# Down product with the high and low parts of Wo streamed as 512 columns

### What is the reference?

```python
x = x + einsum('bij,bjk->bik', T[steps - 1], x)           # 8 batches of 256 x 256

def gated_ffn(x, wi0, wi1, wo):                            # 256 -> 1024 -> 256
    return (gelu(x @ wi0) * (x @ wi1)) @ wo

share  = gated_ffn(x, sWi0, sWi1, sWo)                     # one shared network
expert = gated_ffn(x, Wi0[label], Wi1[label], Wo[label])   # one of 3 drawn labels
gate_in = concatenate([expert[:, 0], share[:, 0]])         # row 0 of each batch
w = softmax(relu(gate_in @ g0) @ g1)
x = x + expert * w[0] + share * w[1]
```

### What was edited?

The three passes of a 128-row slice f become two matmuls. The product's high part is loaded once and Wo's high and low parts, which lie next to each other in the stream, pass as 512 columns into the two halves of a bank; the product's low part with Wo's high part is added onto the second half. So each of the four down products has a bank of its own in two halves, and VectorE adds both halves, scaled: eight additions for a batch instead of four. The row for the gate is copied in two parts and added on VectorE. `front` has no bank of its own any more and shares that of the expert's second product. To make room, `T_sb` lies on `h_blocks`, and `z_terms` is one row of 512.

```diff
-        T_sb = sb("T_sb", [P, SC, S])
+        T_sb = h_blocks[:, :, :, :, :].rearrange("p (a b) c s r -> p a (b c s r)", a=SC)
-        z_terms = sb("z_terms", [P, DC, 2 * D])
+        z_terms = sb("z_terms", [P, 2 * D])
-        down = [ps(f"down{c}", [P, 2, D]) for c in range(SC)]
-        front = ps("front", [P, SC, D])
-        spare = ps("spare", [P, SC, D])
+        down = [[ps(f"down{net}_{c}", [P, 2, D]) for c in range(SC)] for net in ("shared", "expert")]
+        front = down[EXPERT][1]
...
+                act.wait_ge(down_shared_ready[0], b + 1)
+                wait(act, row_done, b)
+                nc.scalar.copy(gate_parts[0:1, 1], down[SHARED][0][0:1, :, :]).then_inc(shared_row_done, 1)
                 act.wait_ge(down_ready[0], b + 1)
-                nc.scalar.copy(gate_row[0:1, :], down[0][0:1, :, :].rearrange("p a d -> p (a d)")
-                               ).then_inc(row_done, 1)
+                nc.scalar.copy(gate_parts[0:1, 0], down[EXPERT][0][0:1, :, :]).then_inc(expert_row_done, 1)
...
+            def add_scaled(dst, product, net_weight, onto):
+                return nc.vector.scalar_tensor_tensor(out=dst, in0=product, scalar=wgt[:, net_weight:net_weight + 1],
+                                                      in1=onto, op0=ALU.mult, op1=ALU.add)
...
+                dve.wait_ge(shared_row_done, b + 1)
+                dve.wait_ge(expert_row_done, b + 1)
+                wait(dve, gate_in_ready, b)
+                nc.vector.tensor_tensor(gate_row[0:1], gate_parts[0:1, :, 0, :], gate_parts[0:1, :, 1, :], ALU.add
+                                        ).then_inc(row_done, 1)
                 dve.wait_ge(gate_in_ready, b + 1)
...
                 for c in range(SC):
+                    dve.wait_ge(down_shared_ready[c], b + 1)
+                    add_scaled(sum_hi[:, c, :], down[SHARED][c][:, 0, :], 1, h_keep[:, c, :]
+                               ).then_inc(shared_hi_added, 1)
+                for c in range(SC):
+                    dve.wait_ge(shared_hi_added, SC * b + c + 1)
+                    add_scaled(sum_shared[:, c, :], down[SHARED][c][:, 1, :], 1, sum_hi[:, c, :]
+                               ).then_inc(shared_added, 1)
+                for c in range(SC):
                     dve.wait_ge(down_ready[c], b + 1)
-                    nc.vector.scalar_tensor_tensor(out=part[:, c, :], in0=down[c][:, 0, :], scalar=wgt[:, 0:1],
-                                                   in1=h_keep[:, c, :], op0=ALU.mult, op1=ALU.add
-                                                   ).then_inc(part_done, 1)
-                for c in range(SC):
+                    dve.wait_ge(shared_added, SC * b + c + 1)
+                    add_scaled(sum_hi[:, c, :], down[EXPERT][c][:, 0, :], 0, sum_shared[:, c, :]
+                               ).then_inc(part_done, 1)
                     dve.wait_ge(part_done, SC * b + c + 1)
                     wait(dve, out_stored[c], 16 * b)
-                    nc.vector.scalar_tensor_tensor(out=out_sb[:, c, :], in0=down[c][:, 1, :], scalar=wgt[:, 1:2],
-                                                   in1=part[:, c, :], op0=ALU.mult, op1=ALU.add
-                                                   ).then_inc(final_done[c], 1)
+                    add_scaled(out_sb[:, c, :], down[EXPERT][c][:, 1, :], 0, sum_hi[:, c, :]
+                               ).then_inc(final_done[c], 1)
...
             def down_chunk(c, net):
-                col = {EXPERT: 0, SHARED: 1}[net]
-                terms = [(f, l, r) for f in range(FC) for l, r in PASSES]
-                for i, (f, l, r) in enumerate(terms):
-                    last = nc.tensor.matmul(down[c][:, col, :], prod_split[:, net, l, f, c * P:(c + 1) * P],
-                                            wo_split[:, net, r, f, :], start=i == 0, stop=i == len(terms) - 1)
+                for f in range(FC):
+                    rows = slice(c * P, (c + 1) * P)
+                    nc.tensor.matmul(down[net][c][:, :, :], prod_split[:, net, HI, f, rows], wo_split[:, net, :, f, :],
+                                     start=f == 0, stop=False, skip_group_check=True)
+                    last = nc.tensor.matmul(down[net][c][:, 1, :], prod_split[:, net, LO, f, rows],
+                                            wo_split[:, net, HI, f, :], start=False, stop=f == FC - 1,
+                                            skip_group_check=True)
                 return last
...
+                if kind != "last":
+                    pe.wait_ge(h_done, b + 2)
                 down_chunk(1, EXPERT).then_inc(down_ready[1], 1)
```

More of the change, by code:

```diff
@@ L87, in conditioned_residual_kernel @@
         g0T_sb = sb("g0T_sb", [P, DC, 2 * D])
-        gate_row = sb("gate_row", [1, 2 * D])
+        gate_parts = sb("gate_parts", [1, 2, 2, D])
+        gate_row = sb("gate_row", [1, 2, D])
         gate_in = sb("gate_in", [P, 2 * D])
-        z_terms = sb("z_terms", [P, DC, 2 * D])
+        z_terms = sb("z_terms", [P, 2 * D])
         z = sb("z", [P, DC])
@@ L101, in conditioned_residual_kernel @@
         wgt = sb("wgt", [P, 2])
-        part = sb("part", [P, SC, D])
+        sum_hi = sb("sum_hi", [P, SC, D])
+        sum_shared = sb("sum_shared", [P, SC, D])
         out_sb = sb("out_sb", [P, SC, D])
@@ L107, in conditioned_residual_kernel @@
         up_lin = [ps(f"up_lin{i}", [P, FPT, S]) for i in range(2)]
-        down = [ps(f"down{c}", [P, 2, D]) for c in range(SC)]
-        front = ps("front", [P, SC, D])
-        spare = ps("spare", [P, SC, D])
-        turned0, h_rows0, g0T = (front, spare), down, down
+        down = [[ps(f"down{net}_{c}", [P, 2, D]) for c in range(SC)] for net in ("shared", "expert")]
+        front = down[EXPERT][1]
+        turned0, h_rows0, g0T = down[EXPERT], down[SHARED], down[SHARED]
         steps_landed, labels_landed = sem("steps_landed"), sem("labels_landed")
@@ L139, in conditioned_residual_kernel @@
             ("hT_lo_done", hT_lo_done))}
+        shared_row_done, expert_row_done = sem("shared_row_done"), sem("expert_row_done")
         row_done, gate_in_ready = sem("row_done"), sem("gate_in_ready")
+        down_shared_ready = [sem(f"down{c}_shared_ready") for c in range(SC)]
         z_done, z_relu_done, l_part_done = sem("z_done"), sem("z_relu_done"), sem("l_part_done")
@@ L144, in conditioned_residual_kernel @@
         rec_done, wgt_done, part_done = sem("rec_done"), sem("wgt_done"), sem("part_done")
+        shared_hi_added, shared_added = sem("shared_hi_added"), sem("shared_added")
         final_done = [sem(f"final{c}_done") for c in range(SC)]
@@ L333, in _ @@
                 pool.wait_ge(row_done, b + 1)
-                nc.gpsimd.partition_broadcast(gate_in[:, :], gate_row[0:1, :], P).then_inc(gate_in_ready, 1)
+                nc.gpsimd.partition_broadcast(gate_in[:, :], gate_row[0:1, :, :].rearrange("p a d -> p (a d)"), P
+                                              ).then_inc(gate_in_ready, 1)
                 pool.wait_ge(l_terms_done, b + 1)
@@ L508, in batch @@
                     dve.wait_ge(g1_landed, 16)
+                dve.wait_ge(shared_row_done, b + 1)
[3 more added lines that the diff above has]
+                                        ).then_inc(row_done, 1)
                 dve.wait_ge(gate_in_ready, b + 1)
                 for m in range(DC):
-                    nc.vector.scalar_tensor_tensor(out=z_terms[:, m, :], in0=gate_in[:, :], scalar=1.0,
+                    wait(dve, z_done, DC * b + m)
+                    nc.vector.scalar_tensor_tensor(out=z_terms[:, :], in0=gate_in[:, :], scalar=1.0,
                                                    in1=g0T_sb[:, m, :], op0=ALU.mult, op1=ALU.mult,
@@ L581, in h_product @@
                 pe.wait_ge(tT_lo_done, b + 1)
+                wait(pe, final_done[1], b - 1)
                 for c in range(SC):
@@ L622, in batch @@
                 wait(pe, final_done[0], b)
-                down_chunk(0, SHARED)
+                down_chunk(0, SHARED).then_inc(down_shared_ready[0], 1)
                 pe.wait_ge(prod_lo_done, TILES * (b + 1))
@@ L628, in batch @@
                 wait(pe, final_done[1], b)
-                down_chunk(1, SHARED)
+                down_chunk(1, SHARED).then_inc(down_shared_ready[1], 1)
+                if kind != "last":
+                    pe.wait_ge(h_done, b + 2)
                 down_chunk(1, EXPERT).then_inc(down_ready[1], 1)
```

### What did one profiled run look like?

How to read it: one execution, slowest core, us unless ns; L and a number is a source line. 1 busy time by engine, 2 the same in 40 slices (tenths; PEclk the granted TensorE clock), 3 DMA queues, 4 the chain that set the end, 5 groups by cost and what they waited for, 6 DMA issues and landing times.

```text
span 311.9 us, 6579 instructions
## 1 busy us (share of the span) xinstructions
PE 296.5 (95%) x2444; PEld 295.3 (95%) x2444; DVE 209.4 (67%) x354; ACT 170.3 (55%) x267; POOL 24.2 (8%) x27
## 2 busy tenths in 40 slices
PE   0799799999999999999999999999999999999995
PEld 0789799999999999999999999999999999999995
DVE  0087983798648882778737984579737886378625
ACT  2169563686248742587337762586435862386521
POOL 0000761000010000100010000100010000100010
PEclk9999999999999999999999999999999999999999
DMA  5958396364153615255162633445052641310001
GB/s 155 275 143 298 106 308 213 93 200 138 50 154 104 201 64 150 68 171 182 34 152 71 198 117 96 106 148 209 19 154 76 202 134 34 101 36 0 2 0 34
DMA packets 47838, 38.95 MB, mean 125 GB/s; under 512 B 17364, under 2 KB 38612, under 8 KB 47828
## 3 DMA queue, kind: packets, MB, share of 16 engines
q1 hardware_dynamic: 47828, 38.81, 41.1%
HBM read 34.87 MB, written 3.93 MB: 124 GB/s over the span
## 4 chain that ended last, share of the span: by engine, by line
PE 90%; issue 4%; DVE 4%; POOL 0%; ACT 0%; POOLq 0%; DVEq 0%; ACTq 0%
PE up_lin L597 28%; PE up_gate L597 28%; PE down L606 28%; PE front L574 3%; PE up_lin L635 2%; DVE wi_split L474 1%; DVE prod_split L481 1%; DVE prod L494 1%; PE down L574 1%; PE down L663 0%; POOL gate_in L334 0%; DVE tT_split L441 0%; DVE x_split L436 0%; ACT gate_row L403 0%; DVE part L540 0%
## 5 line engine op out<-in xcount | busy, mean ns | idle before, releaser
L597 PE MATMUL up_gate<-hT_split,wi_split 128*128 128x256 f32 x768 | 102.7, 283 | 2.0 <-DVE prod L494 1.9
L597 PE MATMUL up_lin<-hT_split,wi_split 128*128 128x256 f32 x768 | 102.7, 283 | 0.0
L597 PEld LDWEIGHTS up_gate<-hT_split,wi_split 128*128 128x128 f32 x768 | 96.7, 192 | 2.4 <-DVE prod L494 2.1
L597 PEld LDWEIGHTS up_lin<-hT_split,wi_split 128*128 128x128 f32 x768 | 96.7, 192 | 0.2 <-DVE wi_split L474 0.2
L606 PE MATMUL down<-wo_split,prod_split 128*128 128x256 f32 x768 | 93.5, 283 | 0.0
L606 PEld LDWEIGHTS down<-wo_split,prod_split 128*128 128x128 f32 x768 | 92.7, 192 | 0.0
L384 ACT ACTIVATE prod<-up_gate 128x512 f32<-128x512 f32 x64 | 38.3, 599 | 54.4 <-PE up_gate L597 45.1
L494 DVE TENSOR_TENSOR prod<-up_lin,prod 128x512 f32<-128x512 f32 x64 | 44.2, 690 | 33.2 <-PE up_lin L597 27.7
L474 DVE TENSOR_TENSOR wi_split<-raw,wi_split 128x1024 fp32r<-128x1024 f32 x36 | 45.7, 1275 | 1.6 <-ACT wi_split L369 1.5
L481 DVE TENSOR_TENSOR prod_split<-prod,prod_split 128x512 fp32r<-128x512 f32 x64 | 46.1, 721 | 0.7
L374 ACT CAST prod_split<-prod 128x512 fp32r<-128x512 f32 x64 | 39.2, 613 | 9.0 <-DVE prod L494 9.0
(11 more groups left out here) (57 smaller groups left out, 122.1 us busy)
## 6 DMA issues: line engine op xcount, KB each, us to landing
raw<-in_L_cond_Wi_dram SPq DMA_DIRECT2D x32, 512.0 KB, 4.5
raw<-in_L_cond_Wo_dram SPq DMA_DIRECT2D x16, 512.0 KB, 4.0
x_sb<-in_x_dram SPq DMA_DIRECT2D x8, 256.0 KB, 2.7
raw<-in_L_cond_sWi_dram SPq DMA_DIRECT2D x4, 512.0 KB, 7.4
out_dram<-out_sb SPq DMA_DIRECT2D x16, 128.0 KB, 1.7
T_blocks<-in_L_cond_T_dram SPq DMA_DIRECT2D x56, 32.0 KB, 2.3
h_spill<-h_blocks SPq DMA_DIRECT2D x28, 64.0 KB, 1.8
hT_blocks<-h_spill SPq DMA_DIRECT2D x7, 256.0 KB, 2.7
```

Of the source, the lines that this page charges most:

```text
L597: last = nc.tensor.matmul(bank[:, j, :], wi_split[m][:, net, l, c, f * P:(f + 1) * P], hT_split[:, r, c, :], start=i == 0, stop=i == len(t ...
```

### How long did it take before?

| what | value |
|---|---|
| median of three runs | 313.53 us |
| the profiled execution's own span | 311.9 us |
| TensorE busy | 296.5 us (95%); granted clock 9 tenths or more in all 40 slices |
| VectorE busy | 209.4 us (67%) |
| ScalarE busy | 170.3 us (55%) |
| down matmuls (L606) | 768, 93.5 us busy; 28% of the chain that ended last |
| up matmuls (L597) | 1536, 205.4 us busy; 56% of that chain |
| gate-row copy on ScalarE (L403) | 8 of 1x512, 0.58 us each |
| idle time of TensorE put down to VectorE's prod (L494) | 1.9 us, once |

### What was predicted before the run?

The prediction took TensorE to bound the batches: 313.5 - 3.0 (shorter stages) + 2.8 (waits at tile 2) + 2.0 (exposed end), about 315. It predicted 314.9 us, range 312.8 to 316.9, slower by over 0.2% at 0.65.

### What happened to the run time?

The edit cost 2.2% of the run time.

The changed kernel took 320.47 us (median of four, 320.27 to 321.82) beside 313.62 us of four runs of the kernel before: the ratio is 1.0221, 95% interval 1.0191 to 1.0251, so about 6.9 us slower. The span of the profiled execution went from 311.9 to 318.5 us, and what follows divides these 6.6 us. TensorE's granted clock stayed at full speed (mean 0.998).

The account below looks back on a forecast made before the run.

Parts of the forecast that it names:

- A 512-column matmul saves 13.3 ns: TensorE's down stage: two 256-column matmuls become one in 32 places per batch, saving 0.43 us per stage, 3.0 us in seven batches.
- the price per matmul: TensorE: of 120 ns for 256 columns, 13.3 ns beyond 106.7 ns at 2.4 GHz, paid once by a 512-column matmul.
- The gate's weights come 0.3 us later: Gate chain: last row copy half as long, then a 0.69 us VectorE addition; weights about 0.3 us later.
- ScalarE's last copy of the gate's row: Gate chain after the down product: the row's last copy becomes half as long, from 0.58 us before.
- The low part of the next batch's hT: It releases the next batch; it ended 1.43 us ahead and was to keep about 0.7.
- Tile 2 waits 0.4 us: Next batch's up tiles: prod of tile 0 ends about 6.1 us in, tile 2 wants it at 5.76; some 0.4 us wait.
- The end moves by 2.0 us: Last batch: all eight additions are exposed, so out_sb's end, 309.66 before, moves by about 2.0 us.
- Eight additions take 3.4 us: VectorE after the gate's weights: four scaled additions took 1.57 us, eight take about 3.4 with their waits.
- The strongest way to the other side: No wait at tile 2, additions being shorter or overlapping the weight piece: 312.5 us; faster by over 0.2% had chance 0.18.

### Why was the prediction wrong?

The main cause of the slowdown: VectorE's path behind the down product grew by about 2.7 us per batch, 0.9 us in the chain to the gate's weights and 1.8 us in the scaled additions after it. The third up tile of the next batch (tile 2) waits for VectorE's `prod` of that batch's first tile, which stands behind these additions. Before, this path had about 2.2 us of slack: that `prod` ended 1.35 us ahead of tile 2, and VectorE stood idle for 0.81 us in front of it. The longer path and a down stage shorter by 0.2 us overran the slack: tile 2 waited 0.73 us and then ran 0.10 us slower, so TensorE lost 0.83 us in each of seven batches, and the end moved by 2.5 us. With four additions instead of eight the kernel took 312.93 us, 0.35% less than before the change (0.18 to 0.51%); without the addition of the gate's row 315.49 us; with only the three passes of 256 columns put back 320.70 us. Either cut on VectorE's side removes the wait in the batch shown; undoing TensorE's wide matmuls doesn't, and the bank that `front` now shares was the same in all three runs.

The forecast was 314.9 us, range 312.8 to 316.9, slower; measured were 320.47. Its own sum comes to 315.3. The direction was right, and by the mechanism that it named (the eight additions, the wait at tile 2, the exposed end); four sizes were off, all to the same side, and one held:

- *A 512-column matmul saves 13.3 ns, so 0.43 us per stage, 3.0 us in all.* Measured: 0.21 us per stage, 11.31 instead of 11.52, 1.5 us in all. The step that failed is that the price per matmul was taken from a run of equal ones: 512-column matmuls alone, with the low-part pass left out, follow each other in 227 ns, just as the price says, but in turn with 256-column ones a pair takes 353.4 ns instead of 347. With the wide matmuls of a product put first and the narrow ones behind them the stage took 11.17 us.
- *The gate's weights come 0.3 us later.* Measured: 0.9 us, from 11.60 to 12.50 us after the down stage's start. The step that failed is that ScalarE's last copy of the gate's row was taken for half as long, 0.29 us; the diff copies both halves of a bank, so it stayed at 512 elements and 0.58 us. The new VectorE addition came whole on top (0.68 us). The two products of the gate, which now share one row of `z_terms` and so wait for each other, begin 0.74 instead of 0.61 us apart, and handovers between engines, which the forecast didn't name, make up the rest. The low part of the next batch's hT, for which its first tile waits, was ready 0.33 us ahead where 0.7 were forecast; it still didn't bind.
- *Tile 2 waits 0.4 us.* Measured: 0.73 us, and 0.10 more since its first half takes 1.54 us, a term that the forecast didn't have. The wait follows from the two points above: the chain ended about 0.6 us later than thought, and the stage's end, 0.2 us later than thought, gave 0.2 of that back. Over seven batches 5.8 us instead of 2.8: this is the largest of the misses.
- *The end moves by 2.0 us.* Measured: 2.5 us, 1.74 of it by the four further additions, 0.79 by the gate's chain.
- *Eight additions take 3.4 us.* Measured: 3.40 us up to the next instruction; this one held.

Summed with the measured sizes: -1.5 + 5.8 + 2.5 = 6.8 us, beside 6.9 measured.

The strongest way to the other side, no wait at tile 2 at all, gave 312.5 us. It didn't come: the additions took as long as thought and nothing overlapped the weight piece behind them.

### What carries over to other kernels?

A saving on the bottleneck engine that shortens a stage also takes the slack of every chain that runs beside the stage: add up the chain's new work, the stage's saving and the slack before, at each wait, not only where the work is. Near a wait with little slack, read the element count of every copied tile from the slice itself: one row copied at 512 instead of the 256 elements assumed, with an addition behind it, counted in seven batches here. A price per instruction holds for the sequence that it was read from; another mix of sizes needs its own row.

### What did the runs show of the hardware?

Matmuls of 256 and 512 columns, each with its own load of weights, follow their like at 120 ns (96 of them in 11.52 us, the kernel before) and 227 ns (eight in 1.82 us, with the low-part pass left out), at a granted clock of 1.00: columns at 2.4 GHz plus 13.3 ns. The Trainium skill, "TensorE: Matmul & The Clock Gate", section "Back-to-back issue gap", gives N / 2.4 + 2.5 ns for the isolated gap, so 109 and 216 ns, and says that in a stream with weight loads the spacing is set by both, with about 131 ns at 512 columns. The runs here agree with the formula's slope, are 11 ns above it at both widths and far above the 131 ns, and the measurement decides. The two widths in turn need 353.4 ns per pair, 6.7 ns more than the two by themselves; in blocks of eight by width a pair took 349 ns (11.17 us for 32).

After a wait of TensorE at a tile the next twelve matmuls took 1.54 us instead of 1.44, at an unchanged granted clock of 1.00; without the addition of the gate's row it was 1.54 us too, with the wait down to 0.02 us. In the undisturbed stream of up tiles a weight load starts about 0.1 us ahead of its matmul (134.65 against 134.77 us); after the wait the two are recorded at the same time, 136.94:

```profile
136.94 1.49 PEld L623 LDWEIGHTS up_gate<-hT_split,wi_split 128*128 128x128 f32 x12 [0.78 <-DVE prod L507]
```

That the load is what costs the 0.10 us was not tried.
